# Two gather stages of a graph network: row lists signalled apart, network matmuls moved within a turn

**Profile.** One profiled execution on the slowest core, in us unless ns is written; L12 is line 12 of the kernel. 1 busy time (PEld: TensorE's weight loads), 2 busy tenths in 40 slices (PEclk: granted clock), 3 DMA queues, 4 the chain that ended last, 5 costly groups with the idle time before them and its releaser, 6 DMA issues. The chain is left out here.

```text
span 2732.0 us, 51525 instructions
## 1 busy us (share of the span) xinstructions
PE 2291.5 (84%) x10555; PEld 1569.6 (57%) x10556; DVE 1289.9 (47%) x3586; ACT 826.0 (30%) x2370; POOL 1510.5 (55%) x1581
## 2 busy tenths in 40 slices
PE   4677787875999699698889896888899984999998
PEld 1244444444777488456666664344444444999997
DVE  6444444334676423444444442666677755222222
ACT  4655555551111246311222221011111111333332
POOL 1677777774212111277777773767777742444443
PEclk8676667667999799889999998999999996999999
DMA  2133333334777300333443434777777766211221
GB/s 60 51 100 101 98 102 102 104 104 148 230 232 231 89 9 20 95 114 116 121 117 116 121 117 96 226 237 249 221 214 214 215 145 194 35 31 32 36 34 26
DMA packets 221458, 334.93 MB, mean 123 GB/s; under 512 B 100785, under 2 KB 131077, under 8 KB 221274
## 3 DMA queue, kind: packets, MB, share of 16 engines
q0 software_dynamic: 83968, 228.83, 29.6%
q1 hardware_dynamic: 137174, 105.07, 13.4%
q10 hardware_dynamic: 260, 0.40, 0.1%
HBM read 258.97 MB, written 79.45 MB: 124 GB/s over the span
## 5 line engine op out<-in xcount | busy, mean ns | idle before, releaser
L1384 POOL DMA_INDIRECT g_grows<-table,g_idx x832 | 786.2, 945 | 339.6 <-issue 196.7
L1396 PE MATMUL g_psA<-g_grows,g_hot 128*128 128x256 f32 (+1 forms) x1664 | 674.0, 518 | 138.5 <-DMA g_grows<-table,g_idx 89.2
L1396 PEld LDWEIGHTS g_psA<-g_grows,g_hot 128*128 128x128 f32 x1664 | 288.6, 196 | 407.2 <-issue 177.4
L700 POOL DMA_INDIRECT spread_rows<-pay,placei x416 | 404.6, 972 | 139.8 <-issue 92.9
L1416 DVE TENSOR_TENSOR e<-g_psA,e 128x512 f32 x416 | 287.5, 691 | 161.4 <-PE g_psA L1396 109.8
L588 DVE TENSOR_SCALAR hot<-row,base,rec_w 128x128 bf16<-128x128 f32 x416 | 155.0, 373 | 319.0 <-DMA spread_rows<-pay,placei 300.6
L1416 DVE TENSOR_TENSOR xn<-g_psA,xn 128x256 f32 x416 | 176.2, 424 | 264.5 <-PE g_psA L1396 242.4
L630 PE MATMUL psG<-e,hotT 128*128 x1248 | 269.5, 362 | 16.7 <-ACT pay L675 3.6
L825 PE MATMUL r_psA<-r_rows,r_hot 128*128 128x256 f32 x900 | 216.9, 387 | 45.0 <-DVE r_hot L893 41.9
L2163 POOL DMA_INDIRECT out_dram<-e_y,token_to x56 | 129.2, 2307 | 216.2 <-DVE e_y L2136 214.2
L675 ACT ACTIVATE pay<-psG,rec_w 128x256 f32<-128x256 f32 x416 | 195.8, 474 | 115.5 <-PE psG L630 95.3
(11 more groups left out here) (335 smaller groups left out, 2831.0 us busy)
## 6 DMA issues: line engine op xcount, KB each, us to landing
r_rows<-spread_rows SPq DMA_DIRECT2D x225, 257.0 KB, 3.0
e<-in_L_ffn_W_dram SPq DMA_DIRECT2D x16, 1024.0 KB, 6.4
g_grows<-table,g_idx POOLq DMA_INDIRECT x832, 3.5
rec_w<-records SPq DMA_DIRECT2D x416, 2.0 KB
spread_rows<-pay,placei POOLq DMA_INDIRECT x416
table<-g_out SPq DMA_DIRECT2D x25, 256.0 KB
tokens<-g_pay SPq DMA_DIRECT2D x25, 128.0 KB
x<-in_x_dram SPq DMA_DIRECT2D x1, 3072.0 KB
```

The costliest lines, as they stand in the source:

```text
L700: g.indirect_dma_start(dram.spread, bass.IndirectOffsetOnAxis(ap=place[:, j:j + 1], axis=0), pay[:, j, :], None, bounds_check=sh.E - 1, oo ...
L1384: g.indirect_dma_start(m.rows[:, j, :], None, m.table, bass.IndirectOffsetOnAxis(ap=m.idx[:, j:j + 1], axis=0)).then_inc(m.row_in[j], 16)
L1396: t.matmul(m.psA[:, j % m.B, 0:m.F], m.hot[:, j, :], m.rows[:, j, :], start=True, stop=True).then_inc(m.summed, 1)
```

**Starting point.**

- median of three runs: 2729.3 us
- the profiled execution's own time: 2733.75 us
- its span in the profile: 2732.0 us
- mean granted TensorE clock: 0.892 of full speed
- busy over the span: PE, DVE, ACT, POOL: 2291.5, 1289.9, 826.0, 1510.5 us
- first gather: its first and its last indirect DMA issued: 1137.16 and 1655.78 us
- second gather: its first indirect DMA issued: 1690.19 us
- next stage's first instruction: 2254.51 us

**Task.**

```python
def _gin_agg(h, src, dst, eps, n_nodes):
    agg = jax.ops.segment_sum(h[src], dst, num_segments=n_nodes)
    return (1.0 + eps) * h + agg
...
h = _gin_agg(x, src, dst, eps1, n)
h = jax.nn.relu(h @ W1a + b1a)
h = jax.nn.relu(h @ W1b + b1b)
h = _gin_agg(h, src, dst, eps2, n)
h = jax.nn.relu(h @ W2a + b2a)
out = h @ W2b + b2b
...
x = x + _L1_gnn_ref(_layernorm(x, axis=-1), ...)
x = x + _L1_ffn_ref(_layernorm(x, axis=-1)[None], ...)   # its gate logits are made in the second gather
```

**Patch.** Three edits. A second semaphore, `listed`, is raised by the copy of the eight row lists, and GpSimd waits for it where it waited for `ready`, which is raised by the one-hots behind it; TensorE still waits for `ready`. In the first gather the pieces of the network stand three windows earlier (its row transposes two). In the second the bias and the residual are multiplied in ahead of the product, which starts the accumulation, and the gate's bias ahead of the gate's product; at the end of that gather ScalarE's copies are in another order.

```diff
--- before.py
+++ after.py
@@ -1364,7 +1364,7 @@
         m.psK = cx.enter_context(nc.psum_tensor(f"{name}_psK", [P, 512], F32))
         m.psA = cx.enter_context(nc.psum_tensor(f"{name}_psA", [P, m.B, 512], F32))
         m.row_in = [sem(f"row_in{j}") for j in range(U)]
-        m.ready = sem("ready")
+        m.ready, m.listed = sem("ready"), sem("listed")
         m.summed = sem("summed")
         m.added = sem("added")
         m.counted = sem("counted")
@@ -1379,7 +1379,7 @@
                 if not first:
                     g.wait_ge(m.summed, U * i + j - U + 1)
                 if j % m.H == 0:
-                    g.wait_ge(m.ready, 2 * i + j // m.H + 1)
+                    g.wait_ge(m.listed, 2 * i + j // m.H + 1)
                 tick(g, m.ticks)
                 g.indirect_dma_start(m.rows[:, j, :], None, m.table,
                                      bass.IndirectOffsetOnAxis(ap=m.idx[:, j:j + 1], axis=0)).then_inc(m.row_in[j], 16)
@@ -1401,7 +1401,7 @@
         w = bass.ds(U * i + H * h, H)
         if not (isinstance(i, int) and i == 0):
             v.wait_ge(m.summed, U * i - U + H * h + H)
-        v.tensor_copy(m.idx[:, H * h:H * h + H], c.idx[:, w])
+        v.tensor_copy(m.idx[:, H * h:H * h + H], c.idx[:, w]).then_inc(m.listed, 1)
         key = c.krel[:, w].rearrange("p (h o) -> p h o", o=1).to_broadcast([P, H, P])
         row = m.psK[:, 0:P].rearrange("p (o k) -> p o k", o=1).to_broadcast([P, H, P])
         v.tensor_tensor(m.hot[:, H * h:H * h + H, :], row, key, ALU.is_equal).then_inc(m.ready, 1)
@@ -1514,14 +1514,14 @@
 
             def network(i, j):
 
-                if j == 4:
+                if j == 2:
                     rows_in(i)
-                elif j in (6, 7):
-                    first(i, j - 6)
-                elif j in (9, 10, 11, 12):
-                    second(i, j - 9)
-                elif j in (14, 15):
-                    third(i, j - 14)
+                elif j in (3, 4):
+                    first(i, j - 3)
+                elif j in (6, 7, 8, 9):
+                    second(i, j - 6)
+                elif j in (11, 12):
+                    third(i, j - 11)
 
             def turn(i):
                 for j in range(U):
@@ -1682,17 +1682,16 @@
 
             def last(i, z):
                 if z == 0:
-                    t.wait_ge(act, i)
-                    t.wait_ge(normed, i - 1)
-                else:
                     t.load([reg], c.order[0][0:1, bass.ds(i, 1)])
                     blk = t.snap(reg, min_val=0, max_val=NB - 1)
+                    t.wait_ge(normed, i - 1)
+                    t.matmul(psO[:, 0:D], c.ones[0:1, :], bo[:, :], start=True, stop=False)
+                    t.matmul(psO[:, 0:D], c.ident[:, :], flat(c.x[:, bass.ds(blk, 1), :]), start=False, stop=False)
+                    t.wait_ge(act, i)
                 for k in (2 * z, 2 * z + 1):
-                    t.matmul(psO[:, 0:D], hT[:, k * P:(k + 1) * P], w[:, k, :], start=(k == 0), stop=False)
+                    ins = t.matmul(psO[:, 0:D], hT[:, k * P:(k + 1) * P], w[:, k, :], start=False, stop=(k == HC - 1))
                 if z:
-                    t.matmul(psO[:, 0:D], c.ones[0:1, :], bo[:, :], start=False, stop=False)
-                    t.matmul(psO[:, 0:D], c.ident[:, :], flat(c.x[:, bass.ds(blk, 1), :]), start=False,
-                             stop=True).then_inc(down, 1)
+                    ins.then_inc(down, 1)
 
             def turn_pay(i):
                 t.wait_ge(normed, i)
@@ -1703,9 +1702,10 @@
 
             def score(i):
                 t.wait_ge(payT_done, i - 1)
+                t.matmul(psX[:, D:D + X], c.ones[0:1, :], bgt[:, :], start=True, stop=False)
                 for k in range(KC):
-                    t.matmul(psX[:, D:D + X], payT[:, k * P:(k + 1) * P], wgt[:, k, :], start=(k == 0), stop=False)
-                t.matmul(psX[:, D:D + X], c.ones[0:1, :], bgt[:, :], start=False, stop=True).then_inc(scored, 1)
+                    ins = t.matmul(psX[:, D:D + X], payT[:, k * P:(k + 1) * P], wgt[:, k, :], start=False, stop=(k == KC - 1))
+                ins.then_inc(scored, 1)
 
             def network(i, j):
                 if j == 4:
@@ -1788,10 +1788,10 @@
             network(3)
             with a.Fori(4, NB + 2) as i:
                 network(i)
-            keep(NB + 1)
+            note(NB)
             root(NB + 1)
             norm(NB + 1)
-            note(NB)
+            keep(NB + 1)
             lift(NB + 1)
             note(NB + 1)
```

**Effect.** About level: a run takes 0.46% less time than it did.

The median fell from 2729.3 us to 2717.97 us (2715.46 to 2719.77, six runs), a ratio of 0.9954 with a 95% interval of 0.9944 to 0.9965: 10 to 15 us, 11.3 us by the medians. The profiled execution took 2717.62 us, its span is 2715.9 us.

A forecast was written before the change was run, and what follows sets the result against it. GpSimd's indirect gathers were taken as the bound, 20 us for a turn of 16. Gains of 10, 2, 2.4, 3 and 0.6 us sum to 18 us, taken as 16: 2713 us, range 2703 to 2725.

The forecast's parts named there:

- GpSimd's pace of 1.25 us a gather: Both gathers: indirect gathers take 0.945 us each and 0.3 us to the next, 20 us for a turn of 16.
- each gather would begin 1.2 us earlier: Start of both gathers: each begins 1.2 us earlier, 2.4 us together.
- the stalls' term: Second gather: GpSimd, released by the row list, saves 1.1 us for most of ten one-hot stalls, 10 us together.
- the order of bias and residual: Second gather: their matmuls move into the place where TensorE waited 0.58 us for a transfer; pays in some turns, 2 us.
- the first gather's end: First gather, last two windows: the last block's network no longer waits behind a product part and its copies, 3 us.
- The 0.6 us for the second gather's end: Second gather's tail: the change there gives 0.6 us.
- The 2 us taken off: Sum of 18 us taken as 16: slow turns share transfers with expert weights, so earlier gathers may land hardly earlier.
- The rival: First gather: network waits for sums, holds TensorE and later windows; 0.4 us for 25 turns, 2739 us; slower 0.04.

**Why the prediction was right, and where its sum was too large.**

The forecast was a gain of 16 us with a range of 4 to 26; measured were 11.3 us, with an interval of 10 to 15.

The main cause is the signal of the row list. GpSimd's indirect DMAs need only the list of rows, but waited for the one-hot comparison behind it, 1.22 us. With the new signal alone, and nothing else changed, the kernel took 2720.8 us against 2732.0 on the same chip; with the whole change but the old wait put back it took 2724.6 against 2717.05. In the second gather, the time from the first to the last indirect DMA fell from 537.4 to 529.4 us by the signal alone. The whole change gained 11.3 and, timed again, 10.9 us, the signal alone 11.2; so the times show no gain of the other edits on top of it, and what they added is read from single profiles.

That GpSimd's pace of 1.25 us a gather is the floor was right. The first gather took 518.6 us from first to last issue before, and 518.5 to 519.2 us in the profiles of all eight kernels; whatever was moved inside its turns won nothing there.

That each gather would begin 1.2 us earlier was right: the first issue follows VectorE's first copy by 1.39 us instead of 2.51 in the first gather, and by 1.34 instead of 2.47 in the second.

The step that failed is the size of the stalls' term, "about 17 us are to be had", of which the sum took 1.1 us for most of ten stalls and 2 us for the order of bias and residual, 12 us together. The second gather's issues gave 9.5 us. (A turn is 16 gathers, and the 26 turns are counted from 0; of the ten stalls, eight lay in turns 4 to 11 and two in turns 23 and 25.) Two things were missed.

First, the largest stall, in the middle of turn 4, was counted among waits for one-hots because the profile names them as what ended it. More than half of it was a wait for the list, and the list waits for TensorE's windows: GpSimd was free at 1780.3, the list was copied at 1783.45 and the gather went out at 1785.61. Behind the first 1 MB load of expert weights TensorE waits for rows, then works at a granted clock of 0.50. That stall was 5.0 us before, 5.4 with the signal alone and 6.4 and 6.3 with the whole change. With the same loads tied to later turns, turns 4 to 18 fell to 20.0 to 20.7 us and a stall of 4.6 us came with the first load.

Second, the signal and the order of bias and residual share what they save, since no turn in any profile took less than 19.9 us: the signal alone saved 8.0 us of the span, the order alone 3.8, both 9.5. In turns 5 to 11 the stalls were 11.2 us before, 5.4 with the signal alone, 6.5 with the order alone and 2.4 with both. In turn 4 the order lost time. The slow stretch there lasted about 6.8 us in the three kernels with the loads in their old turns and bias and residual behind the product, with stalls of 4.9 to 5.4 us, and 10.3 us in the four with them ahead of it, with stalls of 5.8 to 6.4 us. That the longer slow stretch made the longer stall is not shown by itself.

That the first gather's end would give 3 us was right in size: the way from its last issue to the second gather's first fell from 34.4 to 30.5 us, of which 1.1 us is the earlier start. Before, the last block's sums were picked up 14.56 us behind the last issue, after it 10.25 us: 4.3 us. That is more than forecast, but the pickup in the profile before came late: the three other kernels with the network in its old places picked them up after 13.3 to 13.5 us, the three others with the network moved up after 9.8 to 10.0. In the kernel after, the block's network then ran 1.5 us longer. Stretches of the kernel before, from before the last network to its first products, and of the kernel after (columns: stretch, length, busy us and count of PE, PEld, DVE, ACT, POOL, granted clock, DMA share, GB/s):

```profile
1662.00:1670.00 8.00, 6.03 (x22) 3.18 (x21) 1.70 (x4) 1.86 (x6) 0.00 (x0) 1.00 0.25 25
1670.00:1676.00 6.00, 3.51 (x27) 3.08 (x28) 0.00 (x0) 2.26 (x7) 0.00 (x0) 1.00 0.12 44
```

```profile
1660.00:1665.00 5.00, 3.02 (x11) 1.34 (x9) 1.27 (x3) 1.58 (x3) 0.00 (x0) 1.00 0.54 88
1665.00:1670.00 5.00, 3.81 (x18) 3.38 (x17) 0.00 (x0) 1.07 (x4) 0.00 (x0) 0.66 0.00 0
```

In the kernel after, TensorE was busy 3.02 of 5 us ahead of the last network, with waits of 0.82 and 1.15 us, and got a clock of 0.66 in the stretch that follows; its first product of 16 matmuls took 3.54 us instead of 2.05. Before, it had been busy 6.03 of 8 us and the clock stayed at 1.00. It is not shown that the move costs this clock. The kernel with that move alone and the whole change run again lost it too (3.36 and 3.19 us for the product). But the whole change with the old wait put back did not: TensorE had been just as idle, and the product took 2.05 us.

```profile
1661.00:1666.00 5.00, 2.95 (x10) 1.18 (x8) 1.27 (x3) 1.75 (x4) 0.00 (x0) 1.00 0.44 79
1666.00:1671.00 5.00, 3.52 (x29) 3.33 (x30) 0.00 (x0) 1.34 (x5) 0.00 (x0) 1.00 0.00 0
```

And the kernel with the signal alone, whose network stands in the old places, had a clock of 0.72 there and took 3.34 us:

```profile
1670.00:1676.00 6.00, 4.30 (x24) 3.93 (x24) 0.00 (x0) 1.52 (x5) 0.00 (x0) 0.72 0.07 26
```

The 0.6 us for the second gather's end can't be read from the pair of profiles, 26.96 us before and 26.82 after. The four kernels with that edit took 25.8 to 26.8 us, the four without it 26.8 to 27.7: 0.8 us apart in the mean, in the forecast's direction, with as much spread inside each four.

The 2 us taken off because the slow turns share the transfers with expert weights had a reason that the runs bear out in part. The gathers behind the first load landed late in both kernels, after up to 7.6 us before and 7.4 after instead of 3.7, though TensorE's waits for rows between 1750 and 2225 us fell from 13.3 to 6.6 us in all. What the forecast did not have is the fall of TensorE's clock in turn 4. In the kernel after, the other turns with a load kept the clock at 1.00, and their stalls fell from 11.2 to 2.4 us.

The rival, a slower kernel because the network behind the third window would hold every later window, did not come: with that move alone the first gather's issues span 518.95 us, and 518.5 to 519.0 in the four kernels without it.

**What to carry to other kernels.**

Signal each product of a preparing engine by itself when its readers differ: a DMA that needs a list of 8 numbers per partition should not wait for the 1.22 us comparison that stands behind it. Before adding up stalls by the name the profile gives them, look at the longest one alone: what ended it last may hide who was late. Two edits that attack stalls above the same floor are worth less together than the sum of each (9.5 us against 8.0 and 3.8). And before a fall of the clock is put down to a change, look for it in the kernels without the change: here one of them had it, and one kernel with the change had not.

**What the runs showed of the hardware.**

A wait of TensorE of 2.30 us, a matmul pair of 1.12 us behind it, and the granted clock was 0.50 for the next 10.3 us, 8 of them without a pause in the work. Waits of 2.60, 2.24 and 3.18 us in other kernels were followed by stretches at 0.59, 0.77 and 0.77. How busy TensorE was just before does not settle it: after stretches of 5 us with 3.02 and 2.95 us of work the next 5 us had 0.66 and 1.00.

A direct load of 1 MB on SyncE's queue held back row gathers that GpSimd had issued: behind the first load they landed after 5.5 to 7.4 us instead of 3.7, while the transfers ran at 365 GB/s, well above the 211 to 214 GB/s of turns without a load, and TensorE waited nonetheless. The Trainium skill, "DMA: Bandwidth & Descriptors" (Queues, rings and completion order), says that each transfer engine takes turns between the queues that have work for it; the late rows agree with that, though no run here shows a single engine's order.
